# Sharing the copy of the attention sums between VectorE and ScalarE, spreading the weight gathers, building the bias rows from small operations, and laying out the order anew

**Profiler page.** The page is one execution under the profiler, slowest core; times in us unless marked ns, Lnnn a source line. Parts: engine busy times, 40 slices in busy tenths (PEclk is TensorE's granted clock), DMA queues, the critical chain, the costliest instruction groups (busy, mean ns, idle before and its releaser), DMA issues.

```text
span 767.9 us, 17474 instructions; the slowest of 8 cores (756.5 to 767.9 us)
## 1 busy us (share of the span) xinstructions
PE 667.5 (87%) x5691; PEld 354.6 (46%) x5691; DVE 442.7 (58%) x744; ACT 501.6 (65%) x568; POOL 202.9 (26%) x369
## 2 busy tenths in 40 slices
PE   1678999899789899989999969989999989779955
PEld 1333534344445465545555634445555545335422
DVE  4537277886585454443433323377767777667596
ACT  3342433233358787879888957788789879568146
POOL 1114032432243141202121141221233233651200
PEclk9989999999999999999999988999999999899978
DMA  9997489764281220314300061513222322214224
GB/s 196 204 176 146 64 166 208 174 191 85 83 153 57 43 71 15 62 25 67 74 15 16 16 101 25 180 41 86 74 80 84 84 80 74 84 44 87 92 83 137
DMA packets 81221, 71.88 MB, mean 94 GB/s; under 512 B 60528, under 2 KB 66928, under 8 KB 81136
## 3 DMA queue, kind: packets, MB, share of 16 engines
q1 hardware_dynamic: 71936, 59.36, 30.6%
q0 software_dynamic: 8832, 11.14, 9.7%
q10 hardware_dynamic: 368, 0.27, 0.1%
HBM read 60.66 MB, written 8.52 MB: 90 GB/s over the span
## 4 chain that ended last, share of the span: by engine, by line
PE 51%; DMA 14%; DVE 13%; issue 8%; ACT 6%; POOL 5%; SPq 1%; another core or an unknown queue 1%; DVEq 0%; ACTq 0%; POOLq 0%
PE pj L861 18%; PE yab L981 16%; PE pj L906 9%; PE sps L929 6%; ACT Pr L1412 5%; DMA zr<-yev 4%; DMA zb<-zscr 3%; DMA wkb<-wk 3%; DMA zscr<-zi 2%; DVE yev L1174 2%; POOL Pr L1550 2%; PE sps L931 1%; DVE lnst L1060 1%; DVE lnst L1061 1%
## 5 line engine op out<-in xcount | busy, mean ns | idle before, releaser
L1412 ACT ACTIVATE Pr<-sps,negc 128x1024 bf16<-128x1024 f32 (+1 forms) x416 | 428.8, 1082 | 126.8 <-PE sps L931 113.3
L981 PE MATMUL yab<-Pr,Vsb 64*65 64x512 bf16 (+3 forms) x1900 | 266.3, 346 | 11.4 <-DVE yev L1174 5.7
L1550 POOL TENSOR_TENSOR Pr<-Pr,mk_sb 128x172 bf16<-128x172 bf16 x192 | 103.9, 559 | 239.4 <-ACT Pr L1412 238.2
L981 PEld LDWEIGHTS yab<-Pr,Vsb 64*65 64x65 bf16 x1900 | 116.7, 108 | 105.7 <-issue 56.5
L929 PE MATMUL sps<-QY,Ksb 64*128 64x512 bf16 (+2 forms) x480 | 154.0, 343 | 3.5 <-ACT Pr L1412 1.4
L931 PE MATMUL sps<-QY,Ksb 64*128 64x512 bf16 (+2 forms) x480 | 154.6, 344 | 0.0
L1184 DVE TENSOR_TENSOR QY<-yev,zb 64x512 bf16<-64x512 f32 x64 | 46.8, 732 | 59.5 <-DMA zb<-zscr 58.5
L929 PEld LDWEIGHTS sps<-QY,Ksb 64*128 64x128 bf16 x480 | 44.6, 94 | 47.5 <-issue 21.2
L861 PE MATMUL pj<-wpb,QY 64*128 64x512 bf16 x384 | 57.4, 384 | 9.0 <-DVE ff L1239 6.1
L1174 DVE COPY yev<-yab 65x1024 f32<-65x1024 f32 x32 | 38.9, 1217 | 22.9 <-PE yab L981 22.7
L1390 ACT ACTIVATE Ksb<-pj,bkc 128x384 bf16<-128x384 f32 x40 | 23.2, 580 | 42.2 <-PE pj L906 36.4
(11 more groups left out here) (176 smaller groups left out, 833.7 us busy)
## 6 DMA issues: line engine op xcount, KB each, us to landing
xin<-xkv SPq DMA_DIRECT2D x21, 512.0 KB, 4.9
xr<-xq SPq DMA_DIRECT2D x16, 512.0 KB, 3.7
zb<-zscr SPq DMA_DIRECT2D x31, 256.0 KB
xin<-xq SPq DMA_DIRECT2D x12, 512.0 KB, 5.4
out<-xr SPq DMA_DIRECT2D x12, 512.0 KB, 2.7
wkb<-wk POOLq DMA_DIRECT2D x4, 512.0 KB, 14.2
wqb<-wq POOLq DMA_DIRECT2D x4, 512.0 KB, 10.2
wvb<-wv POOLq DMA_DIRECT2D x4, 512.0 KB, 7.6
```

Source lines behind the costliest of these rows:

```text
L981: mm = PE.matmul(yab[0:65, 512 * hd + n0:512 * hd + n0 + w], Vsb[64 * row:64 * row + 64, c, 65 * h:65 * h + 65], Pr[64 * row:64 * row + 64 ...
L1412: A.activation(out=Pr[:, s % 4, :, 0:wide], in_=sps[s % 2][:, :, 0:wide], func=AF.Exp, bias=negc[:, k:k + 1], scale=0.125).then_inc(s_exp, 1)
L1550: op = G.tensor_tensor(out=view, in0=view, in1=mk[:, j:j + 1, :].broadcast_to([128, 2, BAND]), op=ALU.mult)
```

**Starting point.**

| | before |
|---|---|
| median of 3 runs | 769.08 us (767.36 to 769.24) |
| profiled execution, its own time | 769.03 us |
| span of its slowest core (core 5) | 767.9 us |
| spans of the other cores | 756.5 to 767.8 us |
| TensorE busy | 667.5 us (87%) |
| ScalarE busy | 501.6 us (65%) |
| VectorE busy | 442.7 us (58%) |
| GpSimd busy | 202.9 us (26%) |
| copy `yev<-yab` on VectorE, 32 times | 38.9 us, 1217 ns each |
| exponentials on ScalarE, 416 times | 428.8 us, 1082 ns each |
| gathers `wfb<-wf` issued by GpSimd, 8 times | 448.1 to 456.8 us, 937 to 1066 ns each |

**Task.**

```python
def attn(x):                      # H = 16, D = 64
    q, k, v = heads(x @ Wq + bq), heads(x @ Wk + bk), heads(x @ Wv + bv)
    att = einsum('bhtd,bhsd->bhts', q, k) / sqrt(D)
    att = where(tril & (col % 4 != 3), att, -inf)
    y = einsum('bhts,bhsd->bhtd', softmax(att), v)
    return merge(y) @ Wp + bp

def ffn(x):
    idx = argmax(log_softmax(logits) - log(-log(u)))
    return x @ W[idx] + b[idx]    # W: 8 x 1024 x 1024

x = x + layernorm(attn(layernorm(x)))
x = x + layernorm(ffn(layernorm(x)))
```

**Change tried.** The copy of a pass's sums is made in two halves, head 0 by VectorE and head 1 by ScalarE; the DMA of the sums and the next pass's pv wait for both. The eight gathers of the chosen weights, which GpSimd issued in one run after K unit (7, 7), are issued one at a time, each after five more exponentials. The bias rows, which GpSimd made by twelve operations on up to 128 x 1024 elements (waiting for O unit (7, 1)), are made from two memsets after O unit (3, 1), five operations on 128 x 16 elements, and eight small DMAs of SyncE. The last four row tiles take their biases with the new rows. The durations and landing times of the scheduler, its urgencies, its paces and its idle margins have other values, so that the order of the instructions of all engines is another.

```diff
-            "bound": 0.8, ... "ycopy": 1.14, ...
+            "bound": 0.8, ... "ycopy": 0.61, "ycopyb": 0.5, ...
-LANDS = {"token": 4.8, "feature": 2.6, "zrow": 1.7, "zout": 1.4, "zback": 3.2, "turn": 2.0, "store": 2.4, "resid": 3.8}
+LANDS = {"token": 9.0, "feature": 3.2, "zrow": 5.3, "zout": 1.5, "zback": 6.0, "turn": 2.3, "store": 2.3,
+         "resid": 6.2, "bcol": 3.0}
...
+    first = 2 * BASE[3]
+    for c in range(8):
+        job("pool", "wf", c, ("made", ("K", 7, 7)), ("exp", first - 24 + 5 * c))
+    job("sp", "bcol", 0, ("made", ("O", 3, 1)))
+    job("pool", "biasrow", 0, ("made", ("O", 3, 1)))
+    job("pool", "biasrow", 1, ("bcol", 0), ("biasrow", 0))
+    job("sp", "brow", 0, ("biasrow", 1))
...
-PACE = [1.162, 1.073, 1.016, 0.992]
-IDLE = [-0.1, 0.01, 0.01, -0.0]
+PACE = [0.701, 1.071, 1.032, 1.005]
+IDLE = [-0.01, 0.15, 0.01, 0.03]
...
-    row_at = landed["ycopy", 29] + 1.0
-    for i in range(3):
-        pool.append((row_at + 9.0 * i, "biasrow", i))
-    pool.append((landed["made", ("K", 7, 7)] + 0.5, "wf", 0))
...
                 if k > 0:
                     PE.wait_ge(s_ycopy, k)
+                    PE.wait_ge(s_ycopyb, k)
...
-            V.tensor_copy(out=yev[k % 2][:], in_=yab[0:65, :]).then_inc(s_ycopy, 1)
+            V.tensor_copy(out=yev[k % 2][:, 0:512], in_=yab[0:65, 0:512]).then_inc(s_ycopy, 1)
...
+        def ycopyb(k):
+            A.wait_ge(s_pv, 2 * LAST[k] + 2)
+            if k >= 2:
+                A.wait_ge(s_ynorm, 2 * k - 2)
+            A.activation(out=yev[k % 2][:, 512:1024], in_=yab[0:65, 512:1024], func=AF.Copy).then_inc(s_ycopyb, 1)
...
-        def bias_row(i):
-            ...
-            G.tensor_copy(out=row[:], in_=b[:]).then_inc(s_brow, 1)
-            G.tensor_tensor(out=rest[:], in0=b[:], in1=row[:], op=ALU.subtract).then_inc(s_brow, 1)
-            ...
+        def bias_ground():
+            G.wait_ge(s_unit, UNIT_N["O", 3, 1])
+            G.memset(brow[:], 0.0).then_inc(s_bpart, 1)
+            G.memset(bsel[:], 0.0).then_inc(s_bpart, 1)
+            G.wait_ge(s_bpart, 2)
+            G.memset(bsel[0:3, :], 1.0).then_inc(s_bpart, 1)
+
+        def bias_parts():
+            G.wait_ge(s_bcol, 32)
+            G.tensor_copy(out=bpart[:, 0], in_=bcol[:]).then_inc(s_bpart, 1)
+            for j in range(1, 3):
+                G.wait_ge(s_bpart, 2 * j + 2)
+                G.tensor_tensor(out=bcol[:], in0=bcol[:], in1=bpart[:, j - 1], op=ALU.subtract).then_inc(s_bpart, 1)
+                G.wait_ge(s_bpart, 2 * j + 3)
+                G.tensor_copy(out=bpart[:, j], in_=bcol[:]).then_inc(s_bpart, 1)
...
                 G.wait_ge(s_sel, 8)
                 G.wait_ge(s_unit, UNIT_N["K", 7, 7])
-                for c in range(8):
-                    G.indirect_dma_start(out=wfb[:, c, :], out_offset=None, in_=wf_d,
-                                         in_offset=IndirectOffsetOnAxis(gcol[:, c:c + 1], 0)
-                                         ).then_inc(s_wf[c], 16)
+                G.wait_ge(s_exp, 2 * BASE[3] - 23 + 5 * key)
+                G.indirect_dma_start(out=wfb[:, key, :], out_offset=None, in_=wf_d,
+                                     in_offset=IndirectOffsetOnAxis(gcol[:, key:key + 1], 0)
+                                     ).then_inc(s_wf[key], 16)
...
+            elif kind == "bcol":
+                S.wait_ge(s_unit, UNIT_N["O", 3, 1])
+                S.dma_start(out=bcol[:, 0, :], in_=bp_d[0].rearrange("(p f) -> p f", p=128)).then_inc(s_bcol, 16)
+                S.wait_ge(s_bf, 16)
+                S.dma_start(out=bcol[:, 1, :], in_=bfb[0:1, :]).then_inc(s_bcol, 16)
+            elif kind == "brow":
+                S.wait_ge(s_bpart, 8)
+                for i in range(2):
+                    for j in range(3):
+                        S.dma_start(out=brow[j:j + 1, i, :], in_=bpart[:, j, i, :]).then_inc(s_brow, 16)
```

More of the change, by code:

```diff
@@ L202, in job_us @@
             "feature": 1.25 if kind == "feature" and key >= 10 else 0.93, "token": 0.4,
-            "bound": 0.8, "cmax": 0.16, "croot": 0.55, "negc": 0.2, "ycopy": 1.14, "zrow": 0.5, "zinv": 0.15,
+            "bound": 0.8, "cmax": 0.16, "croot": 0.55, "negc": 0.2, "ycopy": 0.61, "ycopyb": 0.5, "zrow": 0.5, "zinv": 0.15,
             "zout": 0.35, "zback": 0.5, "ynorm": 0.61, "zadd": 0.6, "zstat": 1.51, "zroot": 0.9, "x1": 1.27, "xstat": 1.51,
             "x1root": 0.9, "ln3": 0.74, "turn": 1.25, "fadd": 0.6, "fstat": 1.51, "froot": 0.9, "final": 1.34,
-            "finish": 0.68, "store": 0.4, "resid": 0.4, "ones": 0.2, "load": 0.6}[kind]
-LANDS = {"token": 4.8, "feature": 2.6, "zrow": 1.7, "zout": 1.4, "zback": 3.2, "turn": 2.0, "store": 2.4, "resid": 3.8}
+            "finish": 0.68, "store": 0.4, "resid": 0.4, "ones": 0.2, "load": 0.6, "wf": 1.0, "bcol": 0.9,
+            "biasrow": 2.0, "brow": 3.0}[kind]
+LANDS = {"token": 9.0, "feature": 3.2, "zrow": 5.3, "zout": 1.5, "zback": 6.0, "turn": 2.3, "store": 2.3,
+         "resid": 6.2, "bcol": 3.0}
 LAG = {"pe": 0.37, "dve": 0.3, "act": 0.26, "pool": 0.17, "sp": 0.2}
@@ L217 @@
 LOADS = list(WEIGHTS)
-IN_TURN = ("token", "stats", "rstd", "apply", "feature", "ycopy", "zrow", "zinv", "zout", "zback", "ynorm", "zstat",
+IN_TURN = ("token", "stats", "rstd", "apply", "feature", "ycopy", "ycopyb", "zrow", "zinv", "zout", "zback", "ynorm", "zstat",
            "zroot", "x1", "xstat", "x1root", "ln3", "turn", "fstat", "froot", "final", "finish", "store", "resid")
@@ L354, in jobs_of @@
         job("pe", "pv", (s, which[0]), ("mask" if masked(s) else "exp", s), ("ycopy", k - 1) if new and k else None,
+            ("ycopyb", k - 1) if new and k else None,
             ("evict", ("V", 2 * t + 1, 2, 1)) if opens and k else None,
@@ L368, in jobs_of @@
         last = 2 * LAST[k] + 1
-        job("dve", "ycopy", k, ("pv", (last, 1 if last + 3 < 2 * NP else 2)), ("ynorm", (k - 2, 1)) if k >= 2 else None)
+        summed = ("pv", (last, 1 if last + 3 < 2 * NP else 2))
+        job("dve", "ycopy", k, summed, ("ynorm", (k - 2, 1)) if k >= 2 else None)
+        job("act", "ycopyb", k, summed, ("ynorm", (k - 2, 1)) if k >= 2 else None)
         by = "sp" if k < 31 else "act"
-        job(by, "zrow", k, ("ycopy", k))
+        job(by, "zrow", k, ("ycopy", k), ("ycopyb", k))
         job("dve", "zinv", k, ("zrow", k))
@@ L381, in jobs_of @@
     return jobs, lead, fills, attention
[L384 to L389, removed]
-PACE = [1.162, 1.073, 1.016, 0.992]
-IDLE = [-0.1, 0.01, 0.01, -0.0]
+URGENT = {"ycopy": 1.7, "evict": 1.9, "exp": -1.6, "mask": 10.3, "bound": 5.0, "cmax": 2.8, "croot": 8.8,
+          "negc": -8.7, "zrow": -2.7, "zinv": 1.2, "zout": 18.8, "zback": 10.5, "rstd": -1.6, "final": 5.0,
+          "fadd": -8.0, "store": -0.2, "zstat": -4.2, "x1": -3.9, "resid": 12.5, "stats": -0.8, "weights": 9.5,
+          "turn": 0.9, "x1root": -11.6, "ln3": -3.2, "finish": -1.5, "zroot": -8.8, "zadd": 2.1, "xstat": 6.4,
+          "ones": -13.6, "square": 0.0, "feature": 5.4, "fstat": 3.9, "apply": 3.0, "ynorm": -0.3, "froot": -4.2,
+          "norm": 1.2, "token": 2.8, "load": -2.3, "brow": -3.9, "wf": -2.4, "bcol": 3.1, "biasrow": 7.5,
+          "ycopyb": -1.1}
+PACE = [0.701, 1.071, 1.032, 1.005]
+IDLE = [-0.01, 0.15, 0.01, 0.03]
 SWITCH = 0.1
@@ L561 @@
 FADD_N = numbers(DVE_Q, "fadd")
-BROWS = 16
 def build_nc():
@@ L667, in build_nc @@
     ln3T = [over("ln3Ta", [128, 8, 128], BF16, "bvb", 2048), ln3Tb]
-    brow = [over(f"brow{i}", [128, C], BF16, "QY", 2048 * i) for i in range(2)]
+    brow = over("brow", [128, 2, C], BF16, "QY")
     bsel = over("bsel", [128, 128], BF16, "QY", 4096)
     tst = over("tst", [128, 4, 64], F32, "QY", 4608)
-    brest = [over(f"brest{i}", [128, C], F32, "QY", 8192 + 4096 * i) for i in range(2)]
+    bcol = over("bcol", [128, 2, 8], F32, "QY", 5632)
+    bpart = over("bpart", [128, 3, 2, 8], BF16, "QY", 5696)
     ln3t = [ln3, over("ln3t", [128, C], BF16, "wvb", 8192)]
@@ L734, in build_nc @@
     s_ycopy = sem("s_ycopy")
+    s_ycopyb = sem("s_ycopyb")
     s_zrow = [sem(f"s_zrow{i}") for i in range(2)]
@@ L756, in build_nc @@
     s_done = sem("s_done")
+    s_bcol = sem("s_bcol")
+    s_bpart = sem("s_bpart")
     s_brow = sem("s_brow")
@@ L990, in tail_begin @@
             bank = tail_ps[s - 12][:, eh, :]
-            PE.matmul(bank, bsel[:], brow[0][:, 512 * eh:512 * eh + 512], start=True, stop=False)
+            PE.matmul(bank, bsel[:], brow[:, 0, 512 * eh:512 * eh + 512], start=True, stop=False)
             for c in range(7):
@@ L1001, in tail_o @@
             if s == 12:
-                PE.wait_ge(s_brow, BROWS)
+                PE.wait_ge(s_brow, 96)
                 PE.wait_ge(s_ynorm, 62)
@@ L1012, in tail_o @@
                 PE.wait_ge(s_ycopy, 32)
+                PE.wait_ge(s_ycopyb, 32)
             tail_begin(s, 0)
@@ L1028, in tail_f @@
                 bank = tail_ps[s - 12][:, eh, :]
-                PE.matmul(bank, bsel[:], brow[1][:, 512 * eh:512 * eh + 512], start=True, stop=False)
```

(14 more changed lines are left out.)

**Estimate beforehand.** TensorE was taken to bound the kernel from about 75 us on. The sum was 769.1 - 7 - 9 - 1.5 = 751.6 us, put at 753 because part would return as other waits; 8 times in 10 between 745 and 763.

**After the run.** New time over old: 0.9722, so faster.

The kernel after the change takes 748.93 us (median of 4 runs, 745.8 to 751.15), the kernel before beside it 769.16 us. The ratio is 0.9722 with a 95% interval of 0.9659 to 0.9784: 2.8% less, which is 21 us by this ratio and 20 us by the two medians. The profiled execution took 749.52 us, the span of its slowest core (core 7) is 748.5 us.

A forecast was written before the change was run, and what follows sets the result against it.

The forecast's parts named there:

- the gathers' term: Run of eight gathers, 448 to 458 us: issuing one at a time between masks gives 7 us back of 9.5.
- the bias rows': Bias rows on GpSimd ahead of small roots: 9 us back, from waits of 4.6 and 3.9 us and some low clock.
- the order: New instruction order of all engines: counted as nothing, though it may move by some us either way.
- The term that I sized too low: Low clock of TensorE around the bias rows: some 2 us, within the 9 us counted back there.
- The cause that I gave for the hole: TensorE busy 3.5 of 10 us, 448 to 458 us: masks of the diagonal steps stand behind GpSimd's back-to-back gathers.
- The copy: Shared copy takes 0.6 us from each accumulator handover and the last pass, pushes some exponentials back; net 1.5 us.
- The way to the other side: First-tile pace 0.70 leaves projections late, ScalarE's copies hold up exponentials: 15 to 20 us lost, 771 us; slower 0.06.

**Why the prediction was right in its time and wrong in its terms.**

The time came out within the range (748.9 us against a predicted 753, range 745 to 763), and the direction as forecast. The sum behind it does not hold: the gathers' term was too large, the bias rows' too small, the order was left out, and the errors cancelled. That the time fits is in part luck. The main cause of the measured gain is the new way of making the bias rows: with it alone the kernel took 12.5 us less, more than half of the 21 us.

**The bias rows were mis-sized.** I counted 9 us for taking two runs of wide GpSimd operations out of the way of the layer norms' small roots. With the bias rows alone changed, everything else in the old order, the kernel took 756.2 us against 769.6, ratio 0.9837 (0.9772 to 0.9901), 12.5 us. The mechanism was right: before, a root stood on GpSimd behind an operation of the bias rows, VectorE's normalisation behind the root, its adds behind that, and TensorE behind the adds, which empty the two PSUM banks that all projections share (the root 4.9 us late for VectorE, the adds 4.6 us late for TensorE on core 5). With them gone TensorE's wait for those adds between 600 and 690 us fell from 11.9 to 5.1 us on the mean over the cores, 6.8 us, which is what I had counted for the waits. The term that I sized too low is the clock. In that stretch the granted clock of TensorE was 0.92 to 0.94 on every core before, and 0.98 to 1.00 with the bias rows changed; over the whole kernel TensorE was busy 4.9 us less for the same matmuls, where I had put 2. Such a stretch looks like this before the change (core 5): TensorE idle from about 661 to 665 us, the clock at 0.50 of full speed (1.2 GHz) from 665 to 669 us while it works again, and at 1.00 (2.4 GHz) from 671 us on. The Trainium skill ("TensorE: Matmul & The Clock Gate", Part 1) says that the default state is throttled and that activity releases the throttle; the trace agrees, with 0.50 behind the idle stretch in these rows. Not every pause costs the clock: with the bias rows changed TensorE was idle for 2.7 of the 12 us from 667 to 679 us, at a mean clock of 1.00.

**The gathers were worth far less than the 7 us that I gave them, and this is the step that failed.** I read a hole of 6.5 us and a low clock on the slowest core and counted nearly all of it as time won. The runs show two things in its place. The gain at the hole is real: with the gathers alone spread as in the change, the copy of the 24th of 32 passes starts 6 us earlier (one execution of each kernel). But it is given back: the kernel took 769.2 us against 769.6, ratio 0.9979 (0.9943 to 1.0016). The last gathers now run beside the broadcast of the bias and the first residual tiles, 2.5 MB that SyncE asks for between 467 and 481 us. The small DMA of a pass's sums, issued behind them, lands in 8.0 us in place of 5.9 (mean over the cores); VectorE stands at it with its adds for the output projection queued behind, and TensorE stands 4.5 us for these adds in place of 2.5, again with a low clock behind it. The same gathers issued two exponentials apart in place of five, landed before those loads are asked for on seven of eight cores, keep 3.4 us (764.5 us against 767.3, ratio 0.9956, 0.993 to 0.9982), with 0.9 us of that wait. The Trainium skill ("DMA: Bandwidth & Descriptors", Issuing engines are not separate DMA queues) says that DMAs of any engine run on the same 16 DMA engines and interleave; the trace agrees, in that the gathers issued by GpSimd ahead of SyncE's loads landed in some 4 us and those issued beside them in 6 to 10 us, with the DMA engines busy throughout from 470 to 480 us (share 1.00, 328 GB/s, core 4). I had asked what spreading frees and not what the spread ones would meet.

The cause that I gave for the hole was not the right one on the slowest core either. I had the masks of the diagonal steps stand behind the run of gathers. On cores 0 to 3 TensorE did wait 3.2 us for a mask; on core 5 it waited for none between 440 and 466 us, but 6.5 us for something that the trace does not name (told below). In the kernel after, the DMAs of this stretch land late too (the sums in 6.9 us, the third residual tile in 11.1), yet TensorE waits only 1.1 us for the adds: VectorE's queue now has those of the second row tile ahead of the place where it needs the factor. Whether the spread gives anything on top of the new order was not tried by itself.

**The order was worth 7.6 us, and I had counted nothing.** With the scheduler's new values alone the kernel took 758.9 us against 767.3, ratio 0.9901 (0.9864 to 0.9939), and put on top of the three other parts it gives the same 1%. The scheduler's landing times are the obvious suspect. The old order expected the sums' three DMAs to land in 1.7, 1.4 and 3.2 us; so VectorE, which works its queue in order, stood 51 us for the last and 34 us for the first of them between 100 and 700 us (mean over the cores). The new order expects 5.3, 1.5 and 6.0 us, and the waits fall to 8 and 4 us. But most of that is not where the time was won. Between 200 and 600 us these waits fell from 73 to 8 us, while TensorE, which sets the pace, was busy as long as before (372.2 against 372.6 of 400 us). Its gain lies in the first 200 us (4.0 us more busy) and between 600 and 690 us (4.9 us more busy, at a granted clock of 0.97 in place of 0.93), where its wait for VectorE's adds fell from 11.9 to 3.5 us although the old bias rows still held up the roots (VectorE waited 12.2 us for roots there, from 13.9). So the order covered that delay with other work and did not remove it. Which of the new values does this, paces, urgencies or landing times, stays open: none was tried alone.

**The copy** was given 1.5 us and measured 767.5 us against 769.6, ratio 0.9975 (0.9932 to 1.0017): in line with it, but not shown.

**The way to the other side did not come.** A pace of 0.70 for the first tile was to leave projections to be done late, and ScalarE's copies were to hold up exponentials, at 15 to 20 us. With the new order alone the copy of the first pass starts 10 us earlier, the 16th 9 us, the 24th 4.5 us and the last 11 us, so nothing of that size was lost, though part of the early lead was given back on the way. TensorE does wait more for masks (8.3 us with the order alone and 11.1 us in the kernel after, in place of 4.7) and for the accumulator's copy (12.4 and 10.4 us in place of 5.4; all 100 to 700 us, mean over the cores). The net gain of the order contains this.

Taken together: the four parts alone multiply to 0.9837 x 0.9979 x 0.9975 x 0.9901 = 0.9695, the change measured 0.9722. The two differ by 2 us, which is within the uncertainty of the ratios (some 1%, an estimate from their intervals), so no interaction is seen in the time. In the stretch from 600 to 690 us there is one: the bias rows and the order each took most of the same wait (11.9 us before, 5.1 and 3.5 us with one of them, 0.4 us in the kernel after). Alone, the bias rows give 12.5 us and the order 7.6; what the wide gathers and the copy give lies within the measurement's uncertainty.

**What to carry to other kernels.**

A long operation on an engine that is idle three quarters of the time can set the end, when a short one that others wait for is queued behind it: look at what stands in front of short, urgent work, not at the busy share. A burst of transfers that is spread must be laid against the transfers that follow, or its hole only moves. And a wait that is removed from an engine counts only where the engine that sets the pace stood behind it: VectorE lost 65 us of waits between 200 and 600 us, and TensorE did no more work there.

**What the runs showed of the hardware.**

- The run of eight gathers held up not only GpSimd. Between 448 and 464 us in the kernel before, cores 0 to 3 had TensorE busy 12.5 to 12.8 of 16 us, cores 5, 6 and 7 only 6.3 to 9.5 us, for the same program. On those cores TensorE and ScalarE stood up to 8.4 us at a time with a release that the trace puts down to another core or an unknown queue, while the software queue took 87.6% of the DMA engines (449 to 461 us, core 5). Such waits, on cores 4 to 7 alone, stand in the traces of all four kernels with the gathers in one run, and in none of the four with the gathers spread. What held the engines is not named by the trace and stays open.
- That difference between the dies also hid the gain: with the gathers spread wide, the medians over the runs are 762 to 763 us for cores 0 to 3, 2 to 4 us more than before, and 759 to 762 us for cores 4 to 7, 1 to 7 us less. The slowest core of each run hardly changed.
- A GpSimd operation on 128 x 1024 elements took 1.0 to 3.1 us, one on 128 x 16 elements 0.2 us, and now and then 1.2 us.
